# Adjacency product after layernorm, fp32 on one core: ScalarE's loads placed apart from SyncE's in the first 14 tiles, the first x in two pieces, and the last tile and the last residual arranged anew

## The diff under test

The first group of x has 4 pairs in place of 2 and 2 (the same bytes in fewer pieces), and ScalarE issues the last piece of tile 0 before its first square root. For the other groups the reciprocal comes one place behind the root (`SCALE_PLACE`), and h one place later (`H_AT`). ScalarE issues the two quadrants of a tile at different places: for tiles 1 and 2 one place apart, for tiles 3 to 13 one and four places into the tile (`ISSUE_AT`), and its x loads at places 6 and 7 (`X_ISSUE_AT`). From tile 14 on both are issued as before. In the last tile the pairs at positions 1, 4 and 7 are "D" and those at 2, 3 and 6 "G"; before, only position 3 was "D". For the last chunk the two residuals are summed before the product is back, and one step is left behind it.

```diff
--- before.py
+++ after.py
@@ -55,12 +55,15 @@
               (2, 3), (4, 2), (5, 0), (3, 3), (5, 1), (5, 2), (4, 3), (6, 0),
               (6, 1), (5, 3), (6, 2), (7, 0), (6, 3), (7, 1), (7, 2), (7, 3)]
     WINDOW += [(u, w) for u in range(8, CHUNKS) for w in range(WINDOWS)]
+    LAST = len(WINDOW) - 1
 
     ORDER = [(v, g) for v in range(len(WINDOW)) for g in range(PAIRS)]
     CHUNK_OF = [WINDOW[v][0] for v, _ in ORDER]
     K_OF = [WINDOW[v][1] * PAIRS + g for v, g in ORDER]
     PLACES = len(ORDER)
-    KIND = [KINDS[k] for k in K_OF]
+
+    LAST_KINDS = "PDGGDPGD"
+    KIND = [KINDS[k] if v < LAST else LAST_KINDS[g] for (v, g), k in zip(ORDER, K_OF)]
     SPLITS = [s for s in range(PLACES) if KIND[s] != "P"]
     PLAINS = [s for s in range(PLACES) if KIND[s] == "P"]
     POOLS = [s for s in range(PLACES) if KIND[s] == "G"]
@@ -74,17 +77,24 @@
 
 
 
-    GROUP = [range(0, 2), range(2, 4), range(4, 8), range(8, 16), range(16, 24), range(24, 32)]
-    MOMENTS_AT = [None, None, 0, 9, 26, 48]
-    H_AT = [0, 2, 4, 19, 37, 59]
-    H_STEP = [1, 1, 1, 2, 2, 2]
+    GROUP = [range(0, 4), range(4, 8), range(8, 16), range(16, 24), range(24, 32)]
+    MOMENTS_AT = [None, 0, 9, 26, 48]
+    H_AT = [0, 4, 20, 38, 60]
+    H_STEP = [1, 1, 2, 2, 2]
     GROUPS = len(GROUP)
     GROUP_OF = {k: lg for lg in range(GROUPS) for k in GROUP[lg]}
     MOST = 2 * max(len(group) for group in GROUP)
-    MOMENTS_PLACE = {k: MOMENTS_AT[lg] + k - GROUP[lg][0] for k, lg in GROUP_OF.items() if lg > 1}
-    ROOT_PLACE = [None, 0] + [MOMENTS_PLACE[GROUP[lg][-1]] + 1 for lg in range(2, GROUPS)]
+    MOMENTS_PLACE = {k: MOMENTS_AT[lg] + k - GROUP[lg][0] for k, lg in GROUP_OF.items() if lg > 0}
+    ROOT_PLACE = [None] + [MOMENTS_PLACE[GROUP[lg][-1]] + 1 for lg in range(1, GROUPS)]
+
+    SCALE_PLACE = [None] + [ROOT_PLACE[lg] + (lg > 1) for lg in range(1, GROUPS)]
     H_PLACE = {k: H_AT[lg] + H_STEP[lg] * (k - GROUP[lg][0]) for k, lg in GROUP_OF.items()}
-    X_AFTER_WINDOW = {1: 3, 3: 4, 5: 5}
+    X_AFTER_WINDOW = {1: 2, 3: 3, 5: 4}
+
+
+    ISSUE_AT = [1, 4]
+    X_ISSUE_AT = [6, 7]
+    TOGETHER_FROM = 14
 
 
     COPY_AFTER, BACK_AFTER, SUM_AFTER, WRITE_AFTER, STORE_AFTER = 5, 7, 11, 13, 14
@@ -223,7 +233,6 @@
             load_first_piece(sp, half, 0)
             load_x(sp, half, 1)
             load_first_piece(sp, half, 1)
-            load_x(sp, half, 2)
             load_first_piece(sp, half, 2)
             load_window(sp, half, 1)
             load_x(sp, half, X_AFTER_WINDOW[1])
@@ -285,7 +294,7 @@
             layernorm_scales(0)
             for s in range(PLACES):
                 for lg in range(1, GROUPS):
-                    if s == ROOT_PLACE[lg]:
+                    if s == SCALE_PLACE[lg]:
                         layernorm_scales(lg)
                 if KIND[s] == "G":
                     low_part(s)
@@ -339,25 +348,25 @@
             load_first_piece(act, half, 0)
             load_x(act, half, 1)
             load_first_piece(act, half, 1)
+            load_first_piece(act, half, 2)
 
             act.wait_ge(const_ready, 1)
             nc.scalar.activation(first_root[:, :], eps[:, :], ACT.Sqrt)
             take_root(0)
-            load_x(act, half, 2)
-            load_first_piece(act, half, 2)
             for s in range(PLACES + STORE_AFTER + 1):
-                if s == 2:
-                    load_window(act, half, 1)
-                if s == 4:
-                    load_x(act, half, X_AFTER_WINDOW[1])
-                if s == 7:
-                    load_window(act, half, 2)
-                for v in range(ADJ_RING, len(WINDOW)):
-                    if s == (v - ADJ_RING + 1) * PAIRS:
-                        wait_window_free(act, v)
-                        load_window(act, half, v)
-                    if v in X_AFTER_WINDOW and s == (v - ADJ_RING + 1) * PAIRS + 4:
-                        load_x(act, half, X_AFTER_WINDOW[v])
+                for i in range(2):
+                    if s == 2 + i:
+                        load_window(act, half[i:i + 1], 1)
+                    if s == 4 + i:
+                        load_x(act, half[i:i + 1], X_AFTER_WINDOW[1])
+                    if s == 6 + i:
+                        load_window(act, half[i:i + 1], 2)
+                    for v in range(ADJ_RING, len(WINDOW)):
+                        if s == (v - ADJ_RING + 1) * PAIRS + (ISSUE_AT[i] if v < TOGETHER_FROM else 0):
+                            wait_window_free(act, v)
+                            load_window(act, half[i:i + 1], v)
+                        if v in X_AFTER_WINDOW and s == (v - ADJ_RING + 1) * PAIRS + X_ISSUE_AT[i]:
+                            load_x(act, half[i:i + 1], X_AFTER_WINDOW[v])
                 for lg in range(1, GROUPS):
                     if s == ROOT_PLACE[lg]:
                         take_root(lg)
@@ -450,6 +459,18 @@
                                         a_hi[:, i % HIGH_RING, :, :].bitcast(fp32),
                                         ALU.subtract).then_inc(low_by_vector, 1)
 
+            def sum_last_residual(u):
+
+                dve.wait_ge(res_loaded, 64 * (u + 1))
+                nc.vector.scalar_tensor_tensor(out=x_res[:, :], in0=h_res[:, :], scalar=ALPHA, in1=x_res[:, :],
+                                               op0=ALU.mult, op1=ALU.add).then_inc(res_summed, 1)
+
+            def write_last_out(u):
+                dve.wait_ge(res_summed, u + 1)
+                dve.wait_ge(turned_back, u + 1)
+                nc.vector.scalar_tensor_tensor(out=out_sb[:, :], in0=back[:, u % 2, :], scalar=1.0 - ALPHA,
+                                               in1=x_res[:, :], op0=ALU.mult, op1=ALU.add).then_inc(out_ready, 1)
+
             def add_residual(u):
                 dve.wait_ge(res_loaded, 64 * (u + 1))
                 dve.wait_ge(turned_back, u + 1)
@@ -463,13 +484,10 @@
 
             for k in GROUP[0]:
                 moments_of_pair(k)
-            for k in GROUP[0]:
-                gather_moments(k)
+                if k > 0:
+                    gather_moments(k - 1)
+            gather_moments(GROUP[0][-1])
             layernorm_recip(0)
-            for k in GROUP[1]:
-                moments_of_pair(k)
-            for k in GROUP[1]:
-                gather_moments(k)
             for s in range(PLACES + WRITE_AFTER + 1):
                 if s < PLACES:
                     turn_pair(s)
@@ -477,20 +495,20 @@
                     low_part(s - VECTOR_LAG)
                 for lg in range(1, GROUPS):
                     for k in GROUP[lg]:
-                        if lg > 1 and s == MOMENTS_PLACE[k] + 1:
+                        if lg > 0 and s == MOMENTS_PLACE[k] + 1:
                             gather_moments(k)
-                        if lg > 1 and s == MOMENTS_PLACE[k]:
+                        if lg > 0 and s == MOMENTS_PLACE[k]:
                             moments_of_pair(k)
-                    if s == ROOT_PLACE[lg]:
+                    if s == SCALE_PLACE[lg]:
                         layernorm_recip(lg)
                 for k in SPLIT_K:
                     if s == H_PLACE[k] + 2:
                         low_part_of_h(k)
                 for u in range(CHUNKS):
                     if s == END[u] + SUM_AFTER:
-                        add_residual(u)
+                        add_residual(u) if u < CHUNKS - 1 else sum_last_residual(u)
                     if s == END[u] + WRITE_AFTER:
-                        write_out(u)
+                        write_out(u) if u < CHUNKS - 1 else write_last_out(u)
 
         @block.tensor
         def _(pe):
```

## What the kernel has to compute

```python
# x, L0_gnn_h: (8192, 128) fp32; adj: (8192, 8192) fp32
h = jnp.maximum(_layernorm(x, axis=-1), 0.0)      # eps 1e-05, no scale or shift
return x + (1.0 - 0.1) * (adj @ h) + 0.1 * L0_gnn_h
```

## The kernel as it stood

| | |
|---|---|
| median of 3 runs | 809.96 us |
| profiled execution, its own time | 810.36 us |
| its span | 808.5 us |
| TensorE busy | 770.7 us (95%) |
| VectorE busy | 722.3 us (89%) |
| GpSimd busy | 730.0 us (90%) |
| ScalarE busy | 437.1 us (54%) |
| DMA over the span | 353 GB/s, its 16 engines busy in nearly every slice |

### Its profile

How to read it: one execution, slowest core, us unless ns; L and a number is a source line. 1 busy time by engine, 2 the same in 40 slices (tenths; PEclk the granted TensorE clock), 3 DMA queues, 4 the chain that set the end, 5 groups by cost and what they waited for, 6 DMA issues and landing times.

```text
span 808.5 us, 8482 instructions
## 1 busy us (share of the span) xinstructions
PE 770.7 (95%) x2880; PEld 539.0 (67%) x2880; DVE 722.3 (89%) x782; ACT 437.1 (54%) x496; POOL 730.0 (90%) x353
## 2 busy tenths in 40 slices
PE   2689999999999999999999999999999999999997
PEld 0356666677677676776767667777776777777675
DVE  4589899999899988989898989899998989899894
ACT  3447767665554546545554554644555465455553
POOL 2568899799998999999999999989999999999995
PEclk9789999999999999999999999999999999999999
DMA  9999999999999999999999999999999999999970
GB/s 271 327 356 353 343 369 348 340 365 373 368 368 366 372 376 373 373 376 375 371 370 370 376 378 376 372 376 372 373 374 369 369 372 373 370 372 373 369 256 13
DMA packets 151595, 285.77 MB, mean 353 GB/s; under 512 B 6144, under 2 KB 16384, under 8 KB 151552
## 3 DMA queue, kind: packets, MB, share of 16 engines
q1 hardware_dynamic: 75776, 142.62, 50.9%
q10 hardware_dynamic: 75776, 142.62, 50.9%
HBM read 281.02 MB, written 4.19 MB: 353 GB/s over the span
## 4 chain that ended last, share of the span: by engine, by line
PE 61%; DMA 14%; DVE 13%; ACTq 5%; issue 4%; ACT 3%; POOL 0%; DVEq 0%; POOLq 0%
PE acc L507 17%; PE acc L516 14%; PE acc L530 14%; PE acc L521 14%; DMA adj_sb<-in_adj_dram 14%; DVE raw_t L441 6%; ACTq L179 3%; DVE plain_t L441 3%; DVE a_lo L449 2%; ACT a_hi L328 2%; ACTq L191 1%; DVE turned L441 1%; ACT back L314 1%; PE back L542 1%; DVE back L456 0%
## 5 line engine op out<-in xcount | busy, mean ns | idle before, releaser
L276 POOL TENSOR_TENSOR a_lo<-raw_t,a_hi 128x1024 fp32r<-128x1024 f32 x304 | 720.7, 2412 | 56.7 <-ACT a_hi L328 56.1
L328 ACT CAST a_hi<-raw_t 128x1024 fp32r<-128x1024 f32 x304 | 316.5, 1050 | 270.1 <-DVE raw_t L441 223.6
L441 DVE STREAM_TRANSPOSE raw_t<-adj_sb 128x1024 f32<-128x1024 f32 x304 | 362.1, 1216 | 7.6 <-PE acc L530 4.9
L516 PE MATMUL acc<-a_hi,h_hi 128*128 128x512 f32 x768 | 267.8, 430 | 12.4 <-ACT a_hi L328 12.3
L530 PE MATMUL acc<-a_lo,h_hi 128*128 128x512 f32 x768 | 264.1, 425 | 0.0
L507 PE MATMUL acc<-plain_t,h_plain 128*128 128x512 f32 x512 | 243.3, 598 | 11.6 <-DVE plain_t L441 11.6
L521 PE MATMUL acc<-a_hi,h_lo 128*128 128x512 f32 x768 | 241.2, 396 | 8.6 <-DVE h_lo L411 8.6
L441 DVE STREAM_TRANSPOSE plain_t<-adj_sb 128x1024 f32<-128x1024 f32 x128 | 156.5, 1223 | 42.8 <-DMA adj_sb<-in_adj_dram 42.5
L516 PEld LDWEIGHTS acc<-a_hi,h_hi 128*128 128x128 f32 x768 | 143.0, 190 | 75.4 <-ACT a_hi L328 29.6
L530 PEld LDWEIGHTS acc<-a_lo,h_hi 128*128 128x128 f32 x768 | 145.0, 189 | 58.1 <-issue 28.9
L521 PEld LDWEIGHTS acc<-a_hi,h_lo 128*128 128x128 f32 x768 | 144.9, 189 | 44.4 <-DVE h_lo L411 11.6
(11 more groups left out here) (22 smaller groups left out, 46.4 us busy)
## 6 DMA issues: line engine op xcount, KB each, us to landing
adj_sb<-in_adj_dram SPq DMA_DIRECT2D x126, 1024.0 KB, 16.4
adj_sb<-in_adj_dram ACTq DMA_DIRECT2D x126, 1024.0 KB, 20.1
x_res<-in_x_dram SPq DMA_DIRECT2D x16, 128.0 KB, 11.1
h_res<-in_L_gnn_h_dram SPq DMA_DIRECT2D x16, 128.0 KB, 11.3
x_res<-in_x_dram ACTq DMA_DIRECT2D x16, 128.0 KB, 10.2
h_res<-in_L_gnn_h_dram ACTq DMA_DIRECT2D x16, 128.0 KB, 12.9
out_dram<-acc_sb SPq DMA_DIRECT2D x16, 128.0 KB, 11.3
out_dram<-acc_sb ACTq DMA_DIRECT2D x16, 128.0 KB, 15.9
```

Of the source, the lines that this page charges most:

```text
L276: nc.gpsimd.tensor_tensor(a_lo[:, i % RAW_RING, :, :], raw_t[:, i % RAW_RING, :, :], a_hi[:, i % HIGH_RING, :, :].bitcast(fp32), ALU.subtr ...
L328: nc.scalar.copy(a_hi[:, i % HIGH_RING, :, :], raw).then_inc(a_hi_ready, 1)
L441: nc.vector.transpose(to.rearrange("p t (j r) -> p t j r", r=QUAD), blocks).then_inc(pair_turned, 1)
L516: nc.tensor.matmul(acc[:, u % ACC_RING, :], h_hi[:, k, i, :], a_hi[:, slot, i, :], start=(k == 0 and i == 0), stop=False)
```

## A guess before measuring

The prediction took TensorE and the DMAs as two nearly equal walls, with the end set by tile 33's landing. Its terms, 2.1 + 0 + 0.73 = 2.8 us, gave 807.2 us, range 804.9 to 810.3.

## On the chip

The kernel now needs 0.71% less time.

The changed kernel took 807.2 us (median of 20 runs, 801.49 to 814.35); the kernel before, run 20 times by then, 811.38 us (805.7 to 816.91). Its time is 0.9929 of that of before, 95% interval 0.9907 to 0.995: faster by 0.7%. This ratio, like those of the experiments, is taken over the fast runs alone (the executions at 813.90 and 814.35 us count as slow) and isn't the quotient of the medians, which is 0.9949, or 4.2 us. The median is the forecast to the digit, which is luck: single executions of one kernel lie more than 10 us apart, and more runs moved the median of before from 809.96 to 811.38. The profiled execution took 807.54 us, span 805.5, 3.0 us under 808.5.

A forecast was written before the change was run, and what follows sets the result against it.

The forecast's parts named there:

- The two walls: Whole kernel: TensorE eats 371.6 GB/s and DMA brings 373, so a start must win on both to count.
- the end of the kernel therefore follows from when tile 33 lands: At tile 33 TensorE has nothing in hand; it lands 2.1 us earlier, first matmul near 432.3 us.
- Part 1: Start: ScalarE issues tile 1 near 14.5 us, not 17.41; worth 1.0 us, bounds 0 to 2.3.
- the hole: From 20 to 24 us DMA ran at 268 GB/s against 371, a loss of 1.1 us.
- The gate at tile 6: Tile 6 lands at 105.97 us, so VectorE keeps only 0.4 us of earlier wins unless it lands earlier.
- part 2: Issues apart, reciprocal later: three waits (5.3 us) go; 0.4 us kept at tile 6, 0.7 in tiles 7 to 9.
- The skill's rule: At the start: all issuers' DMAs interleave on the same 16 engines, so an earlier issue wins nothing, 0 us.
- the added delay costs nothing: ScalarE's quadrants issued one and four places into the tile: free while its queue still holds work.
- signs that I named for being wrong: Tile 6 at 106.4 us again, ScalarE's smaller share where rate dips, or TensorE over 3 us in hand at tile 33.
- the slower rival: Tiles 9 to 13: ScalarE's queue runs dry, TensorE 4.6 us late, kernel 3.9 us slower, 813.9 us; chance 0.12.
- Parts 3 and 4: Last tile: kinds save 0 (0.4 lost to 0.2 won); last residual, one step for two, 0.73 us (0.6 to 0.8).
- The sum: Whole kernel: 2.1 + 0 + 0.73 = 2.8 us faster, profiled span 808.5 to 805.7.

The follow-up runs named there:

- run 20: Not a label of a run: the words say that the kernel before was run 20 times by then; median 811.38 us.
- tensor_lighter: The changed kernel with one of the two matmuls of each split pair's a_hi times h_lo product left out; 807.26 us median, ratio to before 0.9982.
- start_only: The kernel before with only the new start: first x in groups of 4 and 4 pairs, ScalarE's last tile 0 issue ahead of the table load; 804.97 us, ratio 0.9941.
- recip_only: The kernel before with only the reciprocals of the three large groups one place behind the root, and h one place later; ratio 1.0004.
- x_groups: The kernel before with first x in groups of 4 and 4 pairs, but ScalarE's last piece of tile 0 still behind the root; ratio 0.9948.
- start_tail: The kernel before with the change's start, last tile and last residual, issues and reciprocals as before; ratio 0.996.
- no_split_issue: The changed kernel with ScalarE's two quadrants issued together at the places of before; ratio to before 0.998.
- issues_only: The kernel before with only ScalarE's issues standing apart (tiles 1 to 13, and x); ratio 1.0012.
- late_tile1: The changed kernel with both of ScalarE's loads of tile 1 issued at place 4, not at places 2 and 3; ratio to before 1.0134.
- tail_only: The kernel before with only the last tile's kinds changed and the last residual summed ahead; ratio 0.9982.

## Review

### Why the prediction was right, and where it was off

**The two walls.** Right, and the runs show it from both sides: tensor_lighter isn't faster, and start_only, which is never starved after tile 10, runs at TensorE's 591.57 us. What I had wrong is that the ceiling of the loads is a constant just above TensorE's 371.6 GB/s. From 220 to 430 us the rate is 364 GB/s in the profile of recip_only, 370 in that of the changed kernel, 372 in that of before and 377 in that of start_only, on either side of TensorE's pace, with the same bytes to bring and the same code from tile 14 on. So the step "the end of the kernel therefore follows from when tile 33 lands" failed: I had tile 33 at 432.3 us on TensorE, it came at 429.45, and the profiled execution then lost 2.6 us more than before did to tile 60. From tile 10 to tile 60 the profiles of before, of the changed kernel and of seven of its parts and variants take 591.5 to 598.3 us. That is a spread of the size of the one between runs of one kernel; that it is the same thing is not shown, since each kernel has one profile.

One thing in these profiles is not explained. The four kernels with the new start and ScalarE's issues together (start_only, x_groups, start_tail, no_split_issue) all take 591.57 us from tile 10 to 60, and ScalarE's queue lags by 0.16 to 0.18 MB at 450 us. The changed kernel and issues_only, with the issues apart, take 597.38 and 597.70, late_tile1 600.5, and their lag is 0.50 to 0.76 MB. So the 4.2 us given back may be a price of the issues apart and not the wall's alone. Against it, recip_only and tail_only need 597.6 and 598.3 us with a lag of 0.20 MB, and the times don't rank the kernels.

**Part 1, the term of 1.0 us (0 to 2.3) at tile 6.** Right in size, within its bounds: the start alone gives 1.6 us at tile 6, against tail_only. The mechanism was as forecast, ScalarE's load of tile 1 at 14.73 us against my 14.5, and the hole is closed. In part it was luck: I priced the hole from the late execution of before, as 1.1 us; from the 312 GB/s of tail_only it is 0.6. The rest is the lag of ScalarE's queue, which I had capped at as much again. From 78 to 94 us tail_only and start_only load the same group of x amid adj, at 342 and at 360 GB/s. Where one queue has rows of 1 KB of x and the other rows of 2 KB of adj, as from 84 to 86 us before, the rate is lowest, 314 GB/s:

```profile
q10 hardware_dynamic: 199, 0.41, 69.0%
q1 hardware_dynamic: 198, 0.22, 37.9%
```

Where most rows of both are x, from 82 to 86 us of the changed kernel, it is 339:

```profile
q1 hardware_dynamic: 587, 0.70, 55.8%
q10 hardware_dynamic: 589, 0.66, 53.4%
```

The two queues bring equally many packets in both stretches, so the queue with x brings half the bytes. With a small lag the x of both queues meets. That this is why a lag lowers the rate is my reading, and was not tested by itself.

**The gate at tile 6** failed. I had VectorE keep 0.4 us of all that part 2 wins before tile 6, since ScalarE's last issue for the tile was at 81.47 us and landed 24.5 us later. Tile 6 started 5.79 us earlier, not 1.4; 1.6 us of this belong to the late profile of before, and of the 4.2 left the reciprocals have 1.7 and the issues apart 0.9. recip_only shows it without the new start: ScalarE issues tile 6 from 78.72 us on (79.45 and 79.79 in tail_only, 81.12 and 81.47 before), and VectorE starts the tile 1.35 us earlier than in tail_only without a wait for it. The issue isn't at a fixed time, since it waits for VectorE to free the ring, and the tile was there when VectorE came. By 120 us the queues of the changed kernel had brought 1.86 MB more than before, 1.26 MB more than tail_only, which is 3.4 us at 371 GB/s.

**The skill's rule.** By "Issuing engines are not separate DMA queues" (the Trainium skill, "DMA: Bandwidth & Descriptors") the term would have been 0. late_tile1 decides against it for this kernel: the same loads issued a few us later by one of two engines cost 2%, and with SyncE's queue nearly alone 213 GB/s were moved from 20 to 24 us, with both 375.

**Part 2.** The three waits of the reciprocals went, as forecast. I counted 0.7 us for tiles 7 to 9 and thought the rest hidden by the gate. With the start they bring 2.0 us at tile 10 (157.3 to 155.3). The issues apart bring 0.8 there, but they are not free, though I had said that the added delay costs nothing. One of the signs that I named for being wrong did come: ScalarE's queue with the smaller share where the rate dips. From 120 to 124 us of the changed kernel, at 245 GB/s (324 in no_split_issue):

```profile
q1 hardware_dynamic: 372, 0.73, 80.8%
q10 hardware_dynamic: 145, 0.26, 26.3%
```

Here it is ScalarE's queue that runs short. By 164 us it is 0.51 MB behind SyncE's in the changed kernel, and 0.18 in no_split_issue. So the mechanism of the slower rival, ScalarE's queue running dry, is real; its price of 4.6 us didn't come at tile 10. Whether it costs more than 0.8 us in the end is open: the profiles after tile 10 hint at it (above), but the intervals of the two kernels overlap.

**Parts 3 and 4.** Nothing for the kinds and 0.73 us for the residual: nothing and 0.74.

**The sum** was 2.8 us. The profiled pair gives 3.0, out of 6.5 won, 4.2 given back and 0.7 at the end, so two of its steps were off in opposite ways: the gate at tile 6, which let far more through, and tile 33, behind which nothing should have been lost. The ratio, 0.7% or 5.8 us, is twice my sum, and the medians' 4.2 us lie between. The forecast was right on the direction and on where the gain is made, and its size was right by compensation. And the start alone, worth 1.6 us at tile 10, is 0.6% faster (0.3 to 0.9%), so a part of what the times show is in no landmark that I read.

### What to carry to other kernels

Where two queues share every tile, look at what each has brought by a certain time: the slower half sets the landing, and an early lag can still be there a hundred us later. A queue that is empty at the start for a few us can cost more than those few us. Before you take a landing as a gate, ask what its issue waits for: if that is the engine that you speed up, the gate moves with it. When load and compute run at one pace, read the gain where it is made, at a landmark of the profile, for the end can give it back.

### What the runs showed of the hardware

With one of the two queues nearly empty the 16 DMA engines moved 213 GB/s (late_tile1, 20 to 24 us), with both filled 375 (the changed kernel), at a share above 1 in both cases. So a busy share near 1 doesn't mean full rate, nor what I read from it in the prediction, that the engines always have work. Two filled queues brought equally many packets, also when those of one were half as long: 198 and 199 in 2 us, 314 GB/s. In long stretches of the same rows the rate differed between executions, 364 to 377 GB/s from 220 to 430 us. At 364 (recip_only) VectorE waited 13.9 us for DMA in this stretch, at 377 (start_only) not at all, so the loads themselves were slower in the one than in the other.
